# Two Fourier layers: fifteen image units turned in the norms, and another order in the first step of the unit pipeline

### What is the reference?

```python
def _L0_conv_ref(x, conv, skip_kernel, skip_bias):
    w = conv[0] + 1j * conv[1]
    x_ft = jnp.fft.rfftn(x, axes=(-3, -2))[..., :16, :16, :]
    out_trunc = jnp.einsum('bxyi,xyio->bxyo', x_ft, w)      # 16 x 16 modes
    spectral = irfftn(zero_padded(out_trunc), s=(256, 256))
    return spectral + x @ skip_kernel + skip_bias

def _L1_conv_ref(x, fw1, fw2, W, b):                        # 32 + 32 rows of 32 modes
    a = rfft2(x)[:, :, :32, :32]
    out = irfft2(blocks(a * fw1, a * fw2))                  # complex products over channels
    return relu(out @ W + b + out)

# x: (8, 256, 256, 64) float32; _gn: group norm, 32 groups of 2 channels
x = x + _L0_conv_ref(_gn(x), conv, skip_kernel, skip_bias)
x = x + _L1_conv_ref(_gn(x), fw1, fw2, W, b)
```

### What does the change do?

`EARLY` goes from 8 to 15. The first four of these units are turned ahead of the conv products, into four free banks (one of them a bank of `ps_S`), and ScalarE takes them before `U`; the other eleven follow where the eight stood. The idle products there go from 34 to 13 and from 12 to 4. In `mix`, the number of units started by a step is rounded down instead of up, so that step 7 has one unit and not two. DVE does the `pick` of step 7 behind the column splits and the splits of units 0 and 1. Ahead of the five groups of columns in step 7 TensorE gets 6, 2, 2, 2 and 2 idle products.

```diff
@@ -343,9 +343,10 @@
 
 
 XH = K0 // 2
-WARM = 6, 34, 12, 16
+WARM = 6, 13, 4, 16
 UW = 4
-EARLY = 8
+EARLY = 15
+EARLY_FIRST = 4
 
 
 def turned_unit(image, u):
@@ -430,7 +431,12 @@
         top, bottom = slice(0, C), slice(C, P)
         halves = (top, bottom)
         corner = U[:, :, :, 0:XH, 0:K0]
-        early_banks = [ps_idle[:, :]] + [b[:, :, :].rearrange("p k y -> p (k y)") for b in ps_U]
+        free_banks = [ps_idle[:, :]] + [b[:, :, :].rearrange("p k y -> p (k y)") for b in ps_U]
+        spectrum_banks = [b[:, :, :].rearrange("p a b -> p (a b)") for b in ps_S]
+
+        def early_bank(u):
+
+            return (free_banks + spectrum_banks)[u] if u < EARLY_FIRST else free_banks[(u - EARLY_FIRST) % 3]
 
         def input_modes(q, d, g):
 
@@ -491,29 +497,30 @@
             for q, d, g in ((0, 0, 1), (1, 0, 1), (0, 1, 1), (1, 1, 1)):
                 dst, src, scale = input_modes(q, d, g)
                 nc.scalar.activation(dst, src, ACT.Copy, scale=scale).then_inc(input_act, 1)
+
+            def take_early(units):
+                for u in units:
+                    act.wait_ge(early_turned, u + 1)
+                    nc.scalar.activation(turned_unit(image, u), early_bank(u).rearrange("p (v hh h) -> p v hh h", v=2, hh=2),
+                                         ACT.Copy).then_inc(early_taken, 1)
+
+            take_early(range(EARLY_FIRST))
             for n in range(4):
                 act.wait_ge(U_ready, n + 1)
                 nc.scalar.activation(U[:, n // 2, n % 2, :, :], ps_U[n % 2][:, :, :], ACT.Copy, scale=w["skip_scale"][:, n % 2:n % 2 + 1]
                                      ).then_inc(U_taken, 1)
-            def take_early(units):
-                for u in units:
-                    act.wait_ge(early_turned, u + 1)
-                    nc.scalar.activation(turned_unit(image, u), early_banks[u % 3].rearrange("p (v hh h) -> p v hh h", v=2, hh=2),
-                                         ACT.Copy).then_inc(early_taken, 1)
-
             for b in range(2):
                 if b == 1:
-                    take_early(range(3))
+                    take_early(range(EARLY_FIRST, EARLY_FIRST + 3))
                 act.wait_ge(picked_used, 4 * (b + 1))
                 for d in range(2):
                     for g in range(2):
                         dst, src, sign = spectrum_of(b, 0, d, g)
                         nc.scalar.activation(dst, src, ACT.Copy, scale=sign).then_inc(turned_act, 1)
 
-            take_early(range(3, 4))
-            take_early(range(4, 6))
+            take_early(range(EARLY_FIRST + 3, EARLY - 2))
             root(2)
-            take_early(range(6, EARLY))
+            take_early(range(EARLY - 2, EARLY))
             act.wait_ge(centered, 1)
             flat = U[:, :, 1, :, :]
             nc.scalar.activation(mixed_in[:, :, :, :, 1], flat, ACT.Copy, scale=rstd[:, 0:1]).then_inc(modes_act, 1)
@@ -665,7 +672,6 @@
                 nc.tensor.matmul(ps_small[:, 64:66], w["pair_mean"][:, :], sums[:, :], start=True, stop=True
                                  ).then_inc(means_ready, 1)
             group_means(3)
-            keep_busy(nc, ps_idle, w["eye"], WARM[1])
             def skip_modes(n):
 
                 q, g = divmod(n, 2)
@@ -674,6 +680,8 @@
                     pe.wait_ge(apply_low, 2)
                 if n >= 2:
                     pe.wait_ge(U_taken, n - 1)
+                else:
+                    pe.wait_ge(early_taken, 2 + n)
                 parts = [t.rearrange("p (k r y) -> p k r y", r=2, y=K1) for t in (modes_high, modes_low[:, :])]
                 for i, (a, b) in enumerate(((0, 0), (0, 1), (1, 0))):
                     for d, half in enumerate(halves):
@@ -689,6 +697,19 @@
                 nc.tensor.matmul(ps_small[:, 128:128 + C], products[top, :, :].rearrange("p d c -> p (d c)"), A[top, :],
                                  start=True, stop=True).then_inc(GA_ready, 1)
 
+            def turn_early(u):
+
+                if u >= EARLY_FIRST:
+                    pe.wait_ge(early_taken, max(u - 2, EARLY_FIRST))
+                    pe.wait_ge(U_taken, 4)
+                for e in range(4):
+                    last = nc.tensor.transpose(early_bank(u)[:, e * P:(e + 1) * P], turned_unit(image, u)[:, e // 2, e % 2, :],
+                                               w["eye"][:, :])
+                last.then_inc(early_turned, 1)
+
+            for u in range(EARLY_FIRST):
+                turn_early(u)
+            keep_busy(nc, spectrum_banks[1], w["eye"], WARM[1])
             pe.wait_ge(input_ready, 2)
 
             def mix(n):
@@ -710,19 +731,10 @@
 
             def turn(n):
                 pe.wait_ge(mix_picked, n + 1)
+                if n == 0:
+                    pe.wait_ge(early_taken, EARLY_FIRST)
                 nc.tensor.transpose(ps_S[n // 4][:, n % 4, :], picked[n % 2][:, :, :].rearrange("p q o -> p (q o)"), w["eye"][:, :]
                                     ).then_inc(picked_used, 1)
-
-            def turn_early(u):
-
-                if u >= 3:
-                    pe.wait_ge(early_taken, u - 2)
-                elif u >= 1:
-                    pe.wait_ge(U_taken, 4)
-                for e in range(4):
-                    last = nc.tensor.transpose(early_banks[u % 3][:, e * P:(e + 1) * P], turned_unit(image, u)[:, e // 2, e % 2, :],
-                                               w["eye"][:, :])
-                last.then_inc(early_turned, 1)
 
             for n in range(XH + 1):
                 if n < XH:
@@ -734,16 +746,16 @@
                 if 1 <= n < 5:
                     skip_modes(n - 1)
                 if n >= 5:
-                    turn_early(n - 5)
+                    turn_early(EARLY_FIRST + n - 5)
             pe.wait_ge(AGA_ready, 2)
             nc.tensor.matmul(ps_small[:, 192:193], scratch[top, :, :].rearrange("p d c -> p (d c)"), w["ones"][top, 0:1],
                              start=True, stop=True).then_inc(square_ready, 1)
-            turn_early(4)
-            turn_early(5)
+            for u in range(EARLY_FIRST + 4, EARLY - 2):
+                turn_early(u)
             keep_busy(nc, ps_S[0][:, :, :].rearrange("p a b -> p (a b)"), w["eye"], WARM[2])
             group_means(6)
-            turn_early(6)
-            turn_early(7)
+            turn_early(EARLY - 2)
+            turn_early(EARLY - 1)
             keep_busy(nc, ps_S[0][:, :, :].rearrange("p a b -> p (a b)"), w["eye"], WARM[3])
 
 
@@ -753,6 +765,9 @@
 BLOCKS_0 = N // W0
 GC = 8
 GROUPS_0 = C // GC
+
+
+START_WARM = 6, 2, 2, 2, 2
 
 
 def mix(nc, image, modes, apply, S, padded, shared, conv_landed, planes, mixed_in, ps_mix, ring, ring_landed, ring_used, conv, fw, w):
@@ -870,7 +885,7 @@
         def units_at(step):
 
             def until(step):
-                return min(UNITS, max(0, -(-(step - START) * UNITS // (UNITS_END - START))))
+                return min(UNITS, max(0, (step - START) * UNITS // (UNITS_END - START)))
             return range(until(step), until(step + 1))
 
         def columns_at(u):
@@ -1068,7 +1083,7 @@
                         next_unit(u)
                 if step % BATCH == 0 and step:
                     take_turned(step)
-                if step < STEPS and step % BATCH == BATCH - 1:
+                if step < STEPS and step % BATCH == BATCH - 1 and step != START:
                     pick(step // BATCH)
                 if step == PLANES_0:
                     for b in range(4):
@@ -1085,6 +1100,7 @@
                     split(0)
                     for u in units[:1]:
                         next_unit(u)
+                    pick(step // BATCH)
                 for u in units[:1]:
                     next_columns(u)
                 if step in project_at:
@@ -1239,6 +1255,9 @@
                 if step == PLANES_0:
                     planes_0()
                 for n in FIRST_COLUMNS.get(step, ()):
+                    if step == START:
+                        pe.wait_ge(T_taken, BATCH)
+                        keep_busy(nc, ps_T, w["eye"], START_WARM[n - 3])
                     columns(n)
                 for u in units[:1]:
                     unit(u)
```

### What did one profiled run look like?

One profiled execution on the slowest core, in us unless ns is written; L12 is line 12 of the kernel. 1 busy time (PEld: TensorE's weight loads), 2 busy tenths in 40 slices (PEclk: granted clock), 3 DMA queues, 4 the chain that ended last, 5 costly groups with the idle time before them and its releaser, 6 DMA issues. The chain is left out here.

```text
span 400.5 us, 8528 instructions; the slowest of 8 cores (396.9 to 400.5 us)
## 1 busy us (share of the span) xinstructions
PE 343.0 (86%) x3421; PEld 188.6 (47%) x3421; DVE 242.2 (60%) x442; ACT 201.6 (50%) x415; POOL 71.5 (18%) x130
## 2 busy tenths in 40 slices
PE   0769989999889599999999999999999985798880
PEld 0435558463453323444444444444434414697770
DVE  0589997258856845365555546655354424988881
ACT  2388784341354645455454645556545423565530
POOL 0034340020024002000000000000000340255550
PEclk9969999988888758888888889999999995999996
DMA  7999980699997939999999999999999950369897
GB/s 191 325 349 300 316 261 2 171 324 348 328 337 220 307 131 275 326 284 320 290 298 288 314 264 312 320 326 342 335 340 306 325 179 2 107 269 336 334 365 275
DMA packets 34534, 110.55 MB, mean 276 GB/s; under 512 B 3136, under 2 KB 5824, under 8 KB 34496
## 3 DMA queue, kind: packets, MB, share of 16 engines
q1 hardware_dynamic: 34208, 109.46, 83.9%
q10 hardware_dynamic: 288, 0.56, 0.6%
HBM read 93.23 MB, written 16.78 MB: 275 GB/s over the span
## 5 line engine op out<-in xcount | busy, mean ns | idle before, releaser
L1160 PE MATMUL ps_mix<-ring,padded 128*32 128x512 f32 x488 | 79.6, 666 | 0.9 <-DMA ring<-in_fw 0.7
L1035 DVE TENSOR_TENSOR x_turned<-ps_turn,x_turned 128x512 f16<-128x512 f32 x56 | 38.7, 691 | 47.7 <-ACT x_turned L963 47.4
L1183 PE MATMUL ps_y<-x_turned,apply 128*128 128x512 f16 x192 | 58.0, 415 | 3.6 <-ACT image L973 3.5
L973 ACT ACTIVATE image<-ps_y 128x512 f32<-128x512 f32 x64 | 38.3, 599 | 41.2 <-PE ps_y L1171 41.1
L224 DVE TENSOR_TENSOR parts<-image,parts 128x512 f16<-128x512 f32 (+1 forms) x58 | 42.4, 792 | 17.1 <-ACT parts L191 16.9
L913 POOL COPY padded<-shared 128x32 f32<-128x32 f32 x64 | 14.9, 239 | 179.4 <-PE ps_mix L1160 176.7
L191 ACT ACTIVATE parts<-image 128x512 f16<-128x512 f32 (+1 forms) x72 | 35.6, 570 | 19.7 <-DMA image<-in_x 19.6
L264 PE MATMUL row_ps<-parts,dft_constants 128*64 128x512 f16 (+1 forms) x216 | 27.9, 389 | 20.0 <-DVE parts L224 19.7
L1148 PE MATMUL ps_turn<-constants,image 128*128 128x128 f32 x224 | 36.7, 290 | 0.0
L1413 PE MATMUL ps_wave<-late_constants,high_tile 128*128 128x256 f16 x128 | 30.0, 274 | 6.3 <-DVE low_tile L1370 6.3
L1183 PEld LDWEIGHTS ps_y<-x_turned,apply 128*128 128x128 f16 x192 | 15.5, 102 | 39.7 <-issue 31.4
(11 more groups left out here) (166 smaller groups left out, 474.9 us busy)
## 6 DMA issues: line engine op xcount, KB each, us to landing
ring<-in_fw SPq DMA_DIRECT2D x122, 512.0 KB, 8.0
out_y<-image SPq DMA_DIRECT2D x14, 1024.0 KB, 6.7
image<-in_x SPq DMA_DIRECT2D x16, 512.0 KB, 15.2
image<-in_x SPq DMA_DIRECT2D x6, 1024.0 KB, 16.8
shared<-in_conv SPq DMA_DIRECT2D x9, 512.0 KB, 10.3
ring<-in_conv SPq DMA_DIRECT2D x7, 512.0 KB, 11.4
shared<-in_fw SPq DMA_DIRECT2D x6, 512.0 KB, 13.2
image<-in_x SPq DMA_DIRECT2D x8, 256.0 KB, 9.0
```

The source lines that it names most:

```text
L973: nc.scalar.activation(image_of(u), ps_y[:, :].rearrange("p (v hh h) -> p v hh h", v=2, hh=2), ACT.Copy, scale=1 / 16).then_inc(y_taken, 1)
L1035: nc.vector.tensor_tensor(part_of(u, 1), turned_of(u), part_of(u, 0), ALU.subtract).then_inc(turn_split, 1)
L1160: last = nc.tensor.matmul(ps_mix[k % 2][32 * j:32 * (j + 1), :, :].rearrange("p e o -> p (e o)"), padded[:, s, j, :], weights[:, j % 2 * 5 ...
L1183: nc.tensor.matmul(ps_y[:, :], apply[:, q, :], x_turned[u % 2][:, p, :], start=(n == 0), stop=False)
```

### What were the times without the change?

| What | Value |
|---|---|
| median of 3 runs (lowest, highest) | 404.67 us (402.37, 415.82) |
| the profiled execution: time; span of its slowest core | 402.54 us; 400.5 us |
| TensorE, DVE, ScalarE, GpSimd busy | 86%, 60%, 50%, 18% |
| granted TensorE clock, mean of the core | 0.885 |
| HBM read, written | 93.23 MB, 16.78 MB |
| stream products (line 1160), 488 records | 79.6 us, 666 ns each |
| transposes of units in the stream (line 1148), 224 records | 36.7 us, 290 ns each |
| last product ahead of the second norm (line 665), idle before it | 0.94 us, for DVE's sums |

### Did it help?

Faster: a run takes 0.63% less time than it did.

The changed kernel took 400.64 us (median of 17 runs, 398.19 to 403.93) where the kernel before took 403.75 us on the same chips (17 runs): a ratio of 0.9937, 95% interval 0.9915 to 0.9959. It is 0.6% faster, some 2.5 us, where 8.3 us had been forecast. Disturbed runs are left out of the ratio. The profiled execution took 401.09 us (402.54 before), its slowest core 399.2 us (400.5).

What follows compares the result with a forecast made beforehand. TensorE was taken to pace the stream up to about 240 us. The first step's 4.2 us plus 4.9 for the transposes, less 0.8 in the norms, gave 8.3 us less: 396.5 us, between 391.5 and 402.5.

Steps and rivals of the forecast that it cites:

- What bounds the stream: In the fw stream up to about 240 us, TensorE sets the pace, so work taken off it there shortens the kernel.
- The transposes: Seven more units need no transposes in the stream, at 0.70 us each: minus 4.9 us while TensorE paces.
- The first step: Around the stream's products of steps 7 and 8, three savings sum to minus 4.2 us.
- One unit less: Step 7 without its second unit: 2.6 us less hold, 1.8 us returning later as TensorE work, net minus 0.8 us.
- DVE's `pick`: In step 7, two DVE operations moved behind the column splits leave the path: minus 1.4 us.
- the idle products between the columns: In step 7, they fill a wait for DVE and keep the clock at 0.81 instead of 0.50: minus 2 us.
- The payback: The second unit moved out of step 7 returns later in the stream as some 1.8 us of TensorE work.
- The norms: Seven units' transposes replace idle products; four fit before the first conv products, three compete with the second norm's chain: plus 0.8 us.

Runs made afterwards that it cites:

- the last profile of the change: The whole change run again without any edit, on the same chip as the version with the mask loaded early: 399.94 us, ratio 0.9950 to the kernel before.

### Why was the prediction wrong?

The prediction said 396.5 us, between 391.5 and 402.5, or 8.3 us less; the measured 400.64 us lies inside that range, but the gain is a third of the forecast one. It summed three terms, and each was mis-sized; a fourth had no place in it.

**What bounds the stream.** Read as TensorE's pace up to about 240 us, from a TensorE that was busy without a pause at a clock of 0.81. That holds in kind: on cores that an execution left at 1.00 the steps 24 to 36 took 37.6 us instead of 41.9. But busy without a pause did not mean that every product taken away shortens it.

**The transposes: forecast 4.9 us, found 2.1. This is the main cause of the small gain.** The prediction priced seven units' transposes at 0.70 us each, from the start of the four to their end, and let all of it shorten the stream. With the norms' part of the change alone (fifteen units turned ahead, fewer idle products), steps 8 to 24 took 52.8 us instead of 54.9, so 0.30 us a unit; in the whole change they took 52.3 us, with eight units' transposes fewer in these steps. Two things were missed. The next product starts before the four transposes end, so that they held TensorE for 0.55 us and not 0.70: 3.8 us for seven units. And 1.0 us of that came back as pauses, which in steps 8 to 24 went from 0.6 to 1.6 us, and to 2.0 us in the whole change. Most of them are waits for ScalarE to write back the unit before: there is one bank for a unit's products, so TensorE has to wait until ScalarE has emptied it, and the transposes had stood in that wait. That the single bank is what is left is read from the waits; a second bank was not tried. A further 0.7 us came back as longer times of the other products; why is open.

**The first step: forecast 4.2 us net, found about 2.5.** The hold between the stream's products of steps 7 and 8 went from 13.0 to 8.4 us. One unit less was worth 2.8 us there (forecast 2.6: with two units back the hold was 11.2 us). DVE's `pick`, moved behind the splits, was forecast at 1.4 us and the idle products between the columns at 2 us; the two came to 1.8 together. They were not tried apart, but the timelines put the miss on the idle products. From the products of step 7 to the last columns it became 1.5 us shorter on core 5, as much as the pick, and there TensorE still waited 1.41 us for DVE. The clock of 0.50 still came, only later and for 3.4 us instead of 10.2, and the unit's three products took 1.46 us, as before. On the one core where it did not come they took 0.96 us, the wait for DVE was the same 1.41 us, and from the last columns on the hold was 0.7 us shorter than on core 5. So the step that failed is that a kept clock shrinks this stretch by 2 us: up to the last columns DVE sets its length, whatever TensorE's clock. The payback was forecast as 1.8 us of TensorE work. Step 52 to the start of the last stage took 45.2 us instead of 43.1, 1.4 us of which went away with two units in the first step; in steps 52 to 63 TensorE's waits for ScalarE rose from 0.4 to 1.7 us.

**A term that was missing.** The clock rises from 0.81 to 1.00 at about 241 us on every core, in the profile before and in the one after, wherever the stream then stands. A core that comes to step 36 at 233 to 237 us does part of the next steps at the lower clock: 14.7 to 14.9 us for four steps, against 13.6 to 13.8 us for those that come at 240 to 244 us. Work won before the rise is thus worth less than it measures; steps 36 to 52 took 0.9 us more.

**The norms: forecast plus 0.8 us, found plus 0.3 us on a core that keeps its clock and 5.7 us on one that does not.** Three of eight cores of the profiled execution fell to a clock of 0.50, two of them for 17.1 us and one for 13.7. They gained 0.7 us over the whole kernel, the other five 4.0 us. Since the slowest core is the time, this cost the rest: on the last chip the cores with a clock near 0.89 became 4.3 us faster, the slowest core 3.0 us.

What set off the falls was found in part. A late landing of the constants that hold the mask which DVE's first conv operation reads is very probably one cause: on 10 cores in all the profiles they came 2.9 us or more after the first conv product while DVE waited for them, and 8 of these fell behind the pause of 1.6 to 2.3 us that this left on TensorE, one of them with the old norms. With the mask loaded early the landing moved nothing any more, but in its one profile no core's constants came that late, so that version doesn't prove it. The shorter row of idle products, which leaves TensorE 0.96 us of pause ahead of the conv products instead of 0.34, is probably another: early falls came on 5 of 40 cores with it and on none of 24 without. No run shows this on its own, since the one with 19 idle products met a clock of 1.00, at which they left a pause of 1.05 us; nor does one show whether the transposes, in the idle products' place, have a part in it. Why the constants landed late in some executions is open as well; in the profile of the kernel before all came within 1.6 us.

In sum, for a core that keeps its clock: 4.6 us won in the hold and 2.6 in steps 8 to 24; 2.1 at the end, 0.9 after step 36 and 0.3 in the norms given back. That makes 3.9 us, and 4.0 were measured.

### What carries over to other kernels?

Price work that is taken off a busy engine by what waits beside it: if the next product needs a bank that another engine must empty first, part of what you remove comes back as a wait, here 1.0 of 3.8 us. And price it by the distance to the start of what follows, not by its own length: 0.55 us here, not 0.70. Read all cores, since a rare loss of clock on one of eight costs in full what the others gain. Idle products and constants that are needed early belong together: a small mask in a large late load can hold up TensorE where the idle products were to keep its clock.

### What did the runs show of the hardware that was not expected?

- A pause of TensorE of 1.6 us behind the first conv products was followed on one core by a granted clock of 0.50, which is 1.2 GHz of 2.4, for 13.7 us, although TensorE was busy for 2.00 of each 2.00 us in most of that time. On the eight cores with a pause of 1.6 to 2.3 us and a fall it was 13.7 to 17.1 us. The norms of the fallen cores took 5.7 us longer than before. The Trainium skill, page "TensorE: Matmul & The Clock Gate", section "What's actually happening", says that the clock is gated by how busy the array has been; the trace agrees that a pause of TensorE comes first.
- The clock of 0.81 from 79 to 240 us is not there in every execution, nor on all cores of one. It went by pairs of cores: in the last profile of the change cores 0, 1, 4 and 5 had it, cores 2, 3, 6 and 7 were at 1.00. A core at 1.00 that kept it took 293.5 us from the first conv product to the end, one at 0.81 303.8 us. The same page of the Trainium skill, section "Seeing it yourself", tells of a current limiter that takes a whole die to 13/16 and holds it while the load lasts. The level fits; here pairs of cores of one die (cores 0 to 3, or 4 to 7) differed, and the clock rose at 237 to 242 us with TensorE still busy, and the measurement decides.
- At 1.00 the weights set more of the pace: in steps 8 to 24 of the last two profiles TensorE's weight loads waited 1.7 to 4.3 us for the ring's DMA on such cores and its products up to 1.6 us, against 0 to 1.1 us and nothing on those at 0.81.
